# Layer 2 of a compressed interaction network: another choice of split groups, and other rings of product and part buffers

**Trace summary.** One profiled execution on the slowest core, in us unless ns is written; L12 is line 12 of the kernel. 1 busy time (PEld: TensorE's weight loads), 2 busy tenths in 40 slices (PEclk: granted clock), 3 DMA queues, 4 the chain that ended last, 5 costly groups with the idle time before them and its releaser, 6 DMA issues.

```text
span 2568.2 us, 31923 instructions
## 1 busy us (share of the span) xinstructions
PE 2464.2 (96%) x8896; PEld 1603.3 (62%) x8896; DVE 2233.3 (87%) x2009; ACT 1294.4 (50%) x1504; POOL 2137.2 (83%) x1303
## 2 busy tenths in 40 slices
PE   0799999999999999999999999999999999999998
PEld 0466666666666666666666666666666666666665
DVE  1799898998889988899898889889899898989986
ACT  1454544554555555555545455545555545445543
POOL 6899898888889888898888889888898888887654
PEclk9999999999999999999999999999999999999999
DMA  4645554644645545654544645535555545645532
GB/s 97 252 163 214 201 207 155 214 183 163 227 167 188 217 148 199 229 182 163 215 182 177 229 154 192 225 131 217 212 177 184 195 181 200 226 147 201 223 118 76
DMA packets 119864, 477.24 MB, mean 186 GB/s; under 512 B 22981, under 2 KB 55254, under 8 KB 79515
## 3 DMA queue, kind: packets, MB, share of 16 engines
q1 hardware_dynamic: 90640, 466.58, 48.4%
q0 software_dynamic: 19968, 5.15, 2.1%
q10 hardware_dynamic: 9163, 4.64, 0.7%
HBM read 468.49 MB, written 7.74 MB: 185 GB/s over the span
## 4 chain that ended last, share of the span: by engine, by line
POOL 55%; PE 22%; issue 21%; DVE 1%; DMA 1%; ACT 0%; POOLq 0%; DVEq 0%; SPq 0%; ACTq 0%
POOL product_lo L439 38%; POOL gathered_x L431 17%; PE z_bank L867 8%; PE z_bank L843 4%; PE z_bank L880 4%; PE z_bank L882 4%; PE xk L835 1%; DVE products L730 1%; PE side L899 0%; DMA x_stack<-x0t_scratch 0%; PE side L907 0%; POOL ids_now L426 0%; DMA ids_all<-in_ids 0%; ACT product_hi L576 0%; PE side L829 0%
## 5 line engine op out<-in xcount | busy, mean ns | idle before, releaser
L439 POOL TENSOR_TENSOR product_lo<-products,product_hi 128x1024 fp32r<-128x1024 f32 (+1 forms) x640 | 1522.3, 2397 | 265.3 <-ACT product_hi L576 256.1
L730 DVE TENSOR_TENSOR products<-xk,x_bcast 128x1024 f32<-128x1024 f32 x1024 | 1210.7, 1212 | 104.1 <-issue 44.8
L576 ACT CAST product_hi<-products 128x1024 fp32r<-128x1024 f32 (+1 forms) x640 | 671.9, 1050 | 846.3 <-DVE products L730 804.9
L867 PE MATMUL z_bank<-products,w_whole 128*128 128x512 f32 (+1 forms) x2176 | 1025.1, 593 | 3.0 <-DVE products L730 3.0
L880 PE MATMUL z_bank<-product_hi,w_hi 128*128 128x512 f32 (+1 forms) x1920 | 852.9, 454 | 31.0 <-ACT product_hi L576 29.4
L843 PE MATMUL z_bank<-product_lo,w_hi 128*128 128x512 f32 (+1 forms) x1920 | 728.0, 460 | 4.2 <-POOL product_lo L439 4.2
L431 POOL DMA_INDIRECT gathered_x<-in_tbl,ids_now x624 | 609.0, 976 | 143.9 <-issue 131.5
L882 PE MATMUL z_bank<-product_hi,w_lo 128*128 128x512 f32 (+1 forms) x1792 | 704.5, 393 | 0.0
L867 PEld LDWEIGHTS z_bank<-products,w_whole 128*128 128x128 f32 (+1 forms) x2176 | 408.0, 189 | 308.1 <-issue 260.7
L843 PEld LDWEIGHTS z_bank<-product_lo,w_hi 128*128 128x128 f32 (+1 forms) x1920 | 360.0, 189 | 218.3 <-issue 139.5
L880 PEld LDWEIGHTS z_bank<-product_hi,w_hi 128*128 128x128 f32 (+1 forms) x1920 | 361.6, 188 | 186.2 <-issue 79.4
(11 more groups left out here) (35 smaller groups left out, 557.5 us busy)
## 6 DMA issues: line engine op xcount, KB each, us to landing
x_bcast<-x0t_scratch SPq DMA_DIRECT2D x256, 1024.0 KB, 6.0
x_pair<-x0t_scratch SPq DMA_DIRECT2D x64, 1638.0 KB
x_bcast<-x0t_scratch SPq DMA_DIRECT2D x64, 768.0 KB, 4.7
x_bcast<-x0t_scratch SPq DMA_DIRECT2D x64, 256.0 KB, 4.6
x_stack<-x0t_scratch SPq DMA_DIRECT2D x64, 234.0 KB
gathered_x<-in_tbl,ids_now POOLq DMA_INDIRECT x624, 3.3
x0t_scratch<-x0t SPq DMA_DIRECT2D x16, 256.0 KB
x0t_scratch<-x0t SPq DMA_DIRECT2D x16, 160.0 KB
```

What stands on the lines that cost most here:

```text
L439: nc.gpsimd.tensor_tensor(product_lo[0:r, at, 0:group.n, :], product_of(i, group, group.c, group.n), product_hi[0:r, at, 0:group.n, :].bit ...
L576: nc.scalar.copy(product_hi[0:r, at, 0:group.n, :], product_of(i, group, group.c, group.n))\
L730: last = nc.vector.tensor_tensor(product_of(i, group, c, n), a.unsqueeze(1).broadcast_to([r, n, COLS]), b, ALU.mult)
L867: last = nc.tensor.matmul(z_now, w_whole[0:r, place[which, c], :], product_of(i, group, c, 1)[:, 0, :], start=(c == 0), stop=(ends and lat ...
```

**Old kernel.**

- median of 3 runs: 2579.4 us (2570.33 to 2580.42)
- the profiled execution: 2570.21 us, span 2568.2 us
- TensorE matmul busy: 2464.2 us (96%)
- VectorE busy: 2233.3 us (87%)
- GpSimd busy: 2137.2 us (83%)
- ScalarE busy: 1294.4 us (50%)
- granted TensorE clock, mean: 0.998 of full speed

**Computes.**

```python
x0 = xk = e                                  # (2048, 39, 16), gathered from 39 tables
for idx, (W, b) in enumerate(params):        # W: (39, fk, 128), fk = 39, 64, 64
    z = relu(einsum('bhd,bkd,hks->bsd', x0, xk, W) + b[None, :, None])
    if idx != n_layers - 1:
        xk = z[:, :64, :]
        direct.append(z[:, 64:, :])
    else:
        direct.append(z)
logit = sum(concatenate(direct, axis=1), axis=-1)
y = relu(relu([logit, dense_ctx] @ W_top1 + b_top1) @ W_top2 + b_top2) @ W_top3
```

**Patch.** Layer 2's groups go from `NGVGNGVGNG` to `VGNGVGNGVG`: one more V group, one N group less, as many G groups. The ring of parts gets a seventh place, and the numbering of its places starts anew in each block. The ring of products counts only the groups that use it (N and G), where it counted V groups too.

```diff
-PARTS = 6
+PARTS = 7
-KINDS = {0: "GVNN", 1: "NGVGNGVGNN", 2: "NGVGNGVGNG"}
+KINDS = {0: "GVNN", 1: "NGVGNGVGNN", 2: "VGNGVGNGVG"}
...
-            number, split = number + 1, split + (kind != WHOLE)
+            number, split, held = number + 1, split + (kind != WHOLE), held + (kind != ON_VECTOR)
...
-        group.all = [g for layer in out for g in layer]
+        group.holders = [g for layer in out for g in layer if g.kind != ON_VECTOR]
...
 def slot(i, group):
-    return (group.number if i is None else START_GROUPS + group.number) % SLOTS
+    return (group.held if i is None else START_HELD + group.held) % SLOTS
 
 def part_slot(i, group):
-    return (group.split if i is None else START_SPLITS + group.split) % PARTS
+    return PARTS - START_SPLITS + group.split if i is None else group.split % PARTS
 
 def slot_before(i, group):
-    at = group.number
-    while True:
-        at -= SLOTS
...
-        if before.kind != ON_VECTOR:
-            return where, before
+    at = group.held - SLOTS
+    if at >= 0:
+        return i, group.holders[at]
...
+    return i - 1, BLOCK[0][0].holders[at]
...
 def splits_before(i, group):
...
-    return number(i - 1, BLOCK[0][0].splits[at])
+    used = group.split + (BLOCK_SPLITS - 1 - group.split) // PARTS * PARTS
+    return number(i - 1, BLOCK[0][0].splits[used])
```

More of the change, by code:

```diff
@@ L77, with __init__ @@
 class Group:
-    def __init__(self, layer, g, number, split, part):
+    def __init__(self, layer, g, number, split, part, held):
         chunks = PAIR_CHUNKS if layer == 0 else CHUNKS
@@ L84, in __init__ @@
         self.kind = KINDS[layer][g]
-        self.number, self.split, self.part = number, split, part
+        self.number, self.split, self.part, self.held = number, split, part, held
         self.same_rows = rows(layer, self.c) == rows(layer, self.c + self.n - 1)
 def stretch(layers):
-    out, number, split, part = [], 0, 0, {ON_VECTOR: 0, ON_POOL: 0, WHOLE: 0}
+    out, number, split, part, held = [], 0, 0, {ON_VECTOR: 0, ON_POOL: 0, WHOLE: 0}, 0
     for layer in layers:
@@ L94, in stretch @@
         for g, kind in enumerate(KINDS[layer]):
-            out[-1].append(Group(layer, g, number, split, part[kind]))
-            number, split = number + 1, split + (kind != WHOLE)
+            out[-1].append(Group(layer, g, number, split, part[kind], held))
+            number, split, held = number + 1, split + (kind != WHOLE), held + (kind != ON_VECTOR)
             part[kind] += 1
     for group in (g for layer in out for g in layer):
-        group.all = [g for layer in out for g in layer]
+        group.holders = [g for layer in out for g in layer if g.kind != ON_VECTOR]
         group.splits = [g for layer in out for g in layer if g.kind != WHOLE]
@@ L108 @@
 assert WHOLE not in (KINDS[1][TWIN // GROUP], KINDS[2][TWIN // GROUP])
-assert BLOCK_GROUPS % SLOTS == 0 and BLOCK_SPLITS % PARTS == 0
+START_HELD, BLOCK_HELD = len(START[0][0].holders), len(BLOCK[0][0].holders)
+assert BLOCK_HELD % SLOTS == 0 and BLOCK_SPLITS >= 2 * PARTS
 LAST, _, _, _ = stretch([1, 0, 2] * (TILES - 1) + [1, 2])
@@ L130, in slot @@
 def slot(i, group):
-    return (group.number if i is None else START_GROUPS + group.number) % SLOTS
+    return (group.held if i is None else START_HELD + group.held) % SLOTS
 def part_slot(i, group):
-    return (group.split if i is None else START_SPLITS + group.split) % PARTS
+    return PARTS - START_SPLITS + group.split if i is None else group.split % PARTS
 def slot_before(i, group):
-    at = group.number
-    while True:
-        at -= SLOTS
[L144 to L151, removed]
-        if before.kind != ON_VECTOR:
-            return where, before
+    at = group.held - SLOTS
+    if at >= 0:
+        return i, group.holders[at]
+    if i is None or is_first(i) and -at > START_HELD:
+        return None, None
+    if is_first(i):
+        return None, START[0][0].holders[at]
+    return i - 1, BLOCK[0][0].holders[at]
 def splits_before(i, group):
@@ L163, in splits_before @@
     if is_first(i):
-        start = START[0][0].splits
-        return number(None, start[at]) if -at <= len(start) else None
-    return number(i - 1, BLOCK[0][0].splits[at])
+        at += START_SPLITS
+        return number(None, START[0][0].splits[at]) if at >= 0 else None
+    used = group.split + (BLOCK_SPLITS - 1 - group.split) // PARTS * PARTS
+    return number(i - 1, BLOCK[0][0].splits[used])
 LAYER_GROUPS = {0: START[0], 1: BLOCK[0], 2: BLOCK[2]}
@@ L713, in multiply @@
             def multiply(i, group):
-                at, before = slot_before(i, group)
                 if group.kind == ON_VECTOR:
@@ L718, in multiply @@
                         dve.wait_ge(lo_ready[ON_VECTOR], part_number(i, group))
-                elif before is not None:
+                elif slot_before(i, group)[1] is not None:
+                    at, before = slot_before(i, group)
                     if before.kind == WHOLE:
```

**Outcome.** The edit cost 1.6% of the run time.

The changed kernel takes 2617.9 us in the median of 4 runs (2616.3 to 2622.5), the kernel before 2576.9 us beside it (2570.3 to 2580.4): 41 us more, a ratio of 1.0165 with a 95% interval of 1.0139 to 1.0191. The profiled execution took 2616.7 us, with a span of 2614.9 us.

A forecast was written before the change was run, and what follows sets the result against it. The prediction took TensorE to bound the kernel where the change acts: 2579.4 us, less 22 for cheaper split groups, plus 4 for added waits, gives 2561 us, range 2544 to 2586.

The forecast's parts named there:

- TensorE bounds the kernel where the change acts: Steady stretch: TensorE's matmuls cover 496 of 500 us, VectorE's work 450, GpSimd's 430, so fewer TensorE passes shorten the time.
- A whole group costs 1.73 us, a split one 1.38, so 0.35 us a tile or 22 us: Layer 2 on TensorE: one two-chunk group goes from whole fp32 to split, saving about 0.35 us in each of 64 tiles.
- The added low part comes after the last product of layer 2, so that group's low part on GpSimd isn't later than before: End of layer 2: VectorE's added 1.21 us low part follows the last product, so it doesn't delay GpSimd's low part.
- 4 us for more waits: Layer 2's opening now needs a cast; TensorE already waits 38 us for casts and 28 for GpSimd's low parts; 4 added.
- The larger rings should hold this down: Eight product places no longer losing turns to PSUM groups, and a seventh part place, should limit the added waits; no separate size.
- The way to slower: half of VectorE's 77 us reaches TensorE, 2595 us: VectorE's margin at layer 2's opening and end is used up, adding 38 us of TensorE waits; chance of slower 0.13.

**Why the prediction was wrong.**

It forecast 2561 us (2544 to 2586), faster by 18; the kernel took 2617.9 us, slower by 41.

**The main cause, which the prediction didn't have, is the instruction fetch at the turns of VectorE's loop,** where it branches back to the loop's start. With eight tiny memsets put ahead of the loop, which move it in VectorE's instruction stream, the changed kernel takes 2556.6 us instead of 2617.9: 61 us, 4.7 us at each of 13 turns. The kernel before gains only 34 us by the same move (2576.9 to 2543.2). So by the medians 28 of the 41 us are the turns, and 13 us are the change as such, loop moved on both sides; the spans of the two profiled executions differ by 12 us. By the ratios to the kernel before in the same session (0.9938 and 0.9849) the change as such costs 0.9%, about 23 us, which leaves 18 us to the turns, since the kernel before was 8 us slower in one session than in the other; the two shares are known no better than that.

Why the same fetch costs more after the change: in the changed kernel's trace VectorE stands still 6.6 us at a turn (86.4 us in 13 waits), in the kernel before 5.0 us, because after the change nothing but the loop's index runs between the first fetch and the second, and because the block ends with a low part, with the branch behind nearly all of the queued work. In the kernel before, the branch came 3.2 us ahead of the end of the queued work, and one product got through between the fetches. With V moved to the end of layer 2 in the kernel before, and no work added, the kernel took 2593.7 us instead of 2571.5 in the same session: the late end alone cost 22 us. It doesn't set the gap alone: with layer 2 of the changed kernel as VGNGVGGVGN the branch came 2.2 us ahead of the end of the queued work and the gap stayed at 6.7 us. How many instructions the first fetch lets run is read from the traces; no run changes that alone. In the changed kernel TensorE runs dry for 3.2 to 4.0 us a turn and behind 12 of the 13 turns comes back at 1.2 GHz; the mean granted clock fell from 0.998 to 0.988. The Trainium skill says, in "Runtime: NRT & Kernel Launch", section "Instruction fetch mechanics", that a taken branch to a target outside the current window forces a fetch before execution can go on; the trace agrees, since behind the branch at 1019.45 no instruction of VectorE starts before 1024.1, when a fetch begun at 1022.3 has landed. Where the loop lies badly the trace has 80 fetches, where it lies well 15.

Point by point:

- *TensorE bounds the kernel where the change acts.* True of the tiles, not of the turns; this step failed. VectorE's 3.4 us without instructions were in the waits before (44.8 us put down to issue) and weren't read as a place where VectorE, not TensorE, sets the time. Shares over 500 us hid them.
- *A whole group costs 1.73 us, a split one 1.38, so 0.35 us a tile or 22 us.* Right: with one chunk of GpSimd's low part of group 7 left out, the third and fourth tiles are 0.40 and 0.38 us shorter than before.
- *The added low part comes after the last product of layer 2, so that group's low part on GpSimd isn't later than before.* This step failed too. The product of group 9, the last, keeps its place, but that of group 7 now lies behind a low part of VectorE, so GpSimd is still busy with group 7 when group 9 comes. In the fourth tile of a block its last low part ends 20.1 us after layer 2's input is fed, instead of 19.0. TensorE took it at 20.15 before, 1.1 us after it was made; now it asks for it at 19.8, waits 0.4 us, and is no earlier than it was.
- *4 us for more waits.* The mis-sized term. With the loop moved on both sides the change costs 13 us by the medians where 22 us were to be won, so the added waits in the tiles are 35 us. 18 us of them are GpSimd's queue at the end of layer 2: with GpSimd's low part of group 7 halved and the loop moved the kernel took 2538.4 us instead of 2556.6 (27 us by the ratios, 0.9833 and 0.9938). The rest goes with waits in the first two tiles of a block, 0.7 us for a low part in layer 1 and 0.6 us for a cast in the trace of that kernel; no run takes them away.
- *The larger rings should hold this down.* Nothing shows it: the rings were not run by themselves, and what they bring stays open.
- *The way to slower: half of VectorE's 77 us reaches TensorE, 2595 us.* The added work by itself wasn't the way: with all of it kept and the groups of layer 2 in another order (V, G, V first; N, G last) the kernel took 2579.5 us.

What isn't shown: why the moved loop needs no fetch at all, where one fetch with all that the first products need was expected. That the loop's start lies just ahead of a boundary between two fetched pieces fits the traces (one instruction before the second fetch in the changed kernel, four in the kernel before), but how much of the stream an engine keeps was not measured.

**What to carry to other kernels.**

A loop on an engine can have a price at its turn that depends on where the loop lies in that engine's instruction stream, as VectorE's has here, so any edit ahead of it or in it can move the time by more than the edit is worth: look for waits put down to issue that come once a turn, and for the packets of the instruction queue, and test with a few idle instructions ahead of the loop before judging the edit. When an order of groups is changed, follow every engine's own queue, also that of an engine whose operations keep their places: here an earlier operation moved and the last one had to wait. Where an operand lies ready only about a microsecond before TensorE takes it, as the last low part here, count that slack before counting fewer passes as gain.

**What the runs showed of the hardware.**

- Eight 128x1 memsets ahead of a loop made a kernel 61 us faster (2617.9 to 2556.6), and another one 34 us (2576.9 to 2543.2).
- From VectorE's branch to the second product behind it the trace has 9.4 us at one turn before and one after the change (1156.2 to 1165.6, and 1019.5 to 1028.9), with two fetches of 8,192 bytes that themselves took 0.3 us each. With the last 1 MB load of a block held back past the turn VectorE's gap was 1.0 us shorter in the mean (5.7 against 6.6 us).
- In the changed kernel the clock fell behind short stops: TensorE's stops of 3.2 to 4.0 us at the turns of the changed kernel were followed at 12 of 13 turns by 3.4 or 6.8 us at a granted clock of 0.5 (1.2 GHz), in which whole groups' weight loads took 0.34 us instead of 0.19.
